# First cross attention: keys projected three batches ahead, tile sums on GpSimd

## The chip, the cores and the metric

The kernel runs on one core of one Trainium2 chip. The metric is device time in microseconds for one execution, the lower the better. The engines are PE (TensorE: matrix products, and the loading of their weights, PEld), DVE (VectorE), ACT (ScalarE), POOL (GpSimd) and SP (SyncE, which here issues DMAs). Each runs its own instructions in order and waits on semaphores for the others.

## The reference, cut to what matters

The model is a chain of four cross attentions and four feed-forward layers over x of 16 batches, 56 tokens, 128 channels, with a context of 16 batches of 1500 rows. The change touches the first cross attention alone: 16 heads of 8 channels.

```python
Q = (query @ Wq + bq).reshape(b, sq, H, HD).transpose(0, 2, 1, 3)
KV = (key_value @ Wkv + bkv).reshape(b, sk, 2, H, HD)
K, V = ...
scores = jnp.einsum('bhqd,bhkd->bhqk', Q, K) * scale
attn = jax.nn.softmax(scores, axis=-1)
out = jnp.einsum('bhqk,bhkd->bhqd', attn, V)
out = out.transpose(0, 2, 1, 3).reshape(b, sq, D)
return out @ Wo + bo
```

The softmax over 1500 keys needs the maximum of each row of scores, the exponentials, and their sum, by which the result is divided.

## The kernel before

`stage_narrow_attention` (from L848) is one stage of the program; each stage ends before the next begins. It handles the 16 batches one after another (n), and the 1500 keys of a batch in 12 tiles of 125 (k). A slot (n, k) is one tile; each engine has a function `run(n, k)` and goes through all slots in the same order, from n = -2 to 16, so that the order within a slot is written out by hand and all waits are semaphores.

What PE does in a slot, in this order:

- `score(n, k)` (L1048): four products, keys of the tile by the queries of four heads each, 125 x 896 scores in two PSUM banks. Slots alternate between two pairs of banks. For k = 0 it waits for `finish_max` of this batch. Keys and queries stand in SBUF as high, low and high parts in 96 rows, and 16 rows that subtract the row maximum.
- `make_k(n + 2, m)` (L1057) for k = 0, 2, 4: a third of the keys (500) of the batch two ahead, from the context `ct`.
- `make_v(n + 1, m)` (L1064) for k = 6, 8, 10: four tiles of v of the next batch. Keys and v share one PSUM bank.
- `maxima(n + 1, i)` (L1073): 24 products of 112 x 500 per batch in slots 0 to 9, three in slots 0, 2, 5 and 7, otherwise two, which yield the next batch's scores once more with queries on the partitions. They go to a ring of two PSUM banks, which `turn` and the output projection use as well.
- `turn(n + 1)` (L1081) for k = 11: turns the maxima over.
- `project` (L1104) for k = 10 of even batches from 2 on: the output projection of two batches.
- `apply(s - 1)` for the tile before: four products v by p (L1092) into the U bank and four products ones by p (L1095) into the other half of the same bank, which yield the sums of p over the keys.

ACT takes the exponential of a tile into one of three buffers p (`exponent`, L1146, which waits until the product three tiles back is done), copies the high part of keys (`high`, L1153), v (`copy_v`, L1160), and u with the sums at slot 1 (`copy_u`, L1168). DVE reads each product's maximum (`read_max`, L1210), makes the low part of keys (`low`, L1204), gathers the maxima in slot 9 and multiplies them into the queries' last 16 rows in slot 11 (`finish_max`, L1229), and in slot 1 divides u of the batch before (`normalise`, L1238 and L1242). In the prologue, slot 11 of n = -2, it has a block of its own, `finish_preparing` (L1254 to L1264). SP moves keys and queries of batch n + 2 with 24 DMAs in slot 5 (L998, L1005) and loads the context of n + 4 in slot 11 (L1010). `high` for m = 0 waits until the DMAs of the batch before have read its buffer. POOL only fills three buffers with ones at the start.

The ring, in order of use, is set by `take` ahead of the code: a product waits until the product two places before it has been read.

Of the kernel before, what the change touches and what calls it, by code (L numbers as in the profile page):

```python
# [17 lines left out]
F32 = mybir.dt.float32  # L18
# [12 lines left out]
KT = 125  # L31
# [816 lines left out]
def stage_narrow_attention(c, zt, scale):  # L848
# [17 lines left out]
    S_BANK, U_BANK, KV_BANK, RING_BANK = 0, 4, 5, 6  # L866
    MAX_SLOTS, Y_AT = 10, 10
    CHUNKS = [(hp, m) for hp in range(H // 2) for m in range(NCH)]
# [4 lines left out]
    def k_at(k):  # L873
        return k // 2 if k in (0, 2, 4) else None

    def v_at(k):
        return (k - 6) // 2 if k in (6, 8, 10) else None

# [7 lines left out]
    take(("bias",))  # L886
    for n in range(-2, B + 1):
        for k in range(NT):
            if k_at(k) is not None and 0 <= n + 2 < B:
                take(("k", n + 2, k_at(k)))  # L890
            if v_at(k) is not None and 0 <= n + 1 < B:
                take(("v", n + 1, v_at(k)))
            if 0 <= n + 1 < B:
                for i in max_at(k):
                    take(("max", n + 1, i))
                if k == NT - 1:
                    take(("turn", n + 1))
            if n >= 2 and n % 2 == 0 and k == Y_AT:
                take(("y", n // 2 - 1))

    def bank_of(key):
# [28 lines left out]
    with ExitStack() as st:  # L930
# [26 lines left out]
        max_parts = sb("max_parts", [TP, H])  # L957
        us = sb("us", [D, 2, QG])
        inverse = sb("inverse", [D, QG])
# [3 lines left out]
        def slots(run):  # L963

            for n in range(-2, B + 1):
                for k in range(NT):
                    run(n, k)

        with nc.Block() as block:
            @block.sync  # L970
            def _(sp):
# [16 lines left out]
                def run(n, k):  # L988
                    m = n + 2
                    if k == 5 and 0 <= m < B:  # L990
                        j = m % BUFS
# [3 lines left out]
                        for g in range(GR):  # L995
                            rows = slice(GH * 8 * g, GH * 8 * (g + 1))
                            for i, part in enumerate((k_high, k_low, k_high)):
                                sp.dma_start(keys[j][GH * 8 * i:GH * 8 * (i + 1), g, :].bitcast(F32),  # L998
                                             part[rows, :].bitcast(F32)).then_inc(sg[f"moved_{j}"], DMA)
                        if m in (0, 2):  # L1000
                            sp.wait_ge(sg["wide_made"], m + 2)
                        for g in range(GR):
                            rows = slice(GH * 8 * g, GH * 8 * (g + 1))
                            for i, wide in enumerate((wide_high, wide_high, wide_low)):
                                sp.dma_start(queries[j][GH * 8 * i:GH * 8 * (i + 1), g, :].bitcast(F32),  # L1005
                                             wide[rows, m, :, :].bitcast(F32).rearrange("p h q -> p (h q)")).then_inc(
                                    sg[f"moved_{j}"], DMA)
                    if k == 11 and BUFS <= n + 4 < B:
                        wait_read(sp, ("v", n + 4 - BUFS, NCH - 1))
# [5 lines left out]
            def moved(eng, n):  # L1015
                eng.wait_ge(sg[f"moved_{n % BUFS}"], 6 * GR * DMA * (n // BUFS + 1))

            @block.tensor
            def _(pe):
# [64 lines left out]
                def apply(s):  # L1084
# [6 lines left out]
                    for g in range(GR):  # L1091
                        pe.matmul(ps[32 * g:32 * (g + 1), U_BANK, 0:QG], v[n % 2][:, k, 32 * g:32 * (g + 1)],  # L1092
                                  p[s % P_BUFS][:, g * QG:(g + 1) * QG], start=(k == 0), stop=(k == NT - 1))
                    for g in range(GR):
                        last = pe.matmul(ps[32 * g:32 * (g + 1), U_BANK, QG:2 * QG], c.ones[0:KT, 0:32],  # L1095
                                         p[s % P_BUFS][:, g * QG:(g + 1) * QG], start=False, stop=(k == NT - 1),
                                         skip_group_check=True)
                    last.then_inc(sg["applied"], 1)

# [8 lines left out]
                def run(n, k):  # L1108
                    s = n * NT + k
                    if 0 <= n < B:  # L1110
                        score(n, k)
                    if k_at(k) is not None and 0 <= n + 2 < B:
                        make_k(n + 2, k_at(k))
                    if v_at(k) is not None and 0 <= n + 1 < B:
# [6 lines left out]
                    if n >= 2 and n % 2 == 0 and k == Y_AT:  # L1121
                        project(n // 2 - 1)
                    if 0 <= s - 1 < B * NT:
                        apply(s - 1)
# [5 lines left out]
            def _(act):  # L1130
# [10 lines left out]
                def exponent(s):  # L1141
                    act.wait_ge(sg["scored"], s + 1)
                    if s >= P_BUFS:
                        act.wait_ge(sg["applied"], s - P_BUFS + 1)
                    bank = S_BANK + 2 * (s % 2)
                    act.activation(two(p[s % P_BUFS][:]), halves(ps[0:KT, bank:bank + 2, :]), ACT.Exp,  # L1146
                                   scale=scale).then_inc(sg["exp_done"], 1)

                def high(n, m):
                    wait_filled(act, ("k", n, m))  # L1150
                    if m == 0 and n:
                        act.wait_ge(sg[f"moved_{(n - 1) % BUFS}"], 6 * GR * DMA * ((n - 1) // BUFS + 1))
                    act.activation(k_high[:, m * CH:(m + 1) * CH], ps[:, bank_of(("k", n, m)), 0:CH],  # L1153
# [10 lines left out]
                def copy_u(n):  # L1164
                    act.wait_ge(sg["applied"], NT * (n + 1))
                    if n:
                        act.wait_ge(sg["u_made"], n)
                    act.activation(us[:], ps[:, U_BANK, 0:2 * QG].rearrange("p (i c) -> p i c", i=2), ACT.Copy).then_inc(sg["u_read"], 1)  # L1168

                def run(n, k):  # L1170
                    if k == 1 and n >= 1:
                        copy_u(n - 1)
                    if 0 <= n < B:
                        exponent(n * NT + k)
                    if k_at(k) is not None and 0 <= n + 2 < B:
                        high(n + 2, k_at(k))
                    if v_at(k) is not None and 0 <= n + 1 < B:
# [6 lines left out]
            def _(pool):  # L1184
                for j in range(BUFS):
                    pool.memset(keys[j][PARTS:ROWS, :, :].bitcast(F32), 1.0).then_inc(sg["ones_made"], 1)

            @block.vector
            def _(dve):
# [44 lines left out]
                def normalise(n):  # L1234
                    dve.wait_ge(sg["u_read"], n + 1)
                    if n:
                        dve.wait_ge(sg["u_made"], n)
                    dve.reciprocal(inverse[:], us[:, 1, :]).then_inc(sg["inverted"], 1)  # L1238
                    dve.wait_ge(sg["inverted"], n + 1)
                    if n >= 2 and n % 2 == 0:  # L1240
                        wait_read(dve, ("y", n // 2 - 1))
                    dve.tensor_tensor(u_norm[:, :, (n % 2) * S:(n % 2 + 1) * S],  # L1242
                                      us[:, 0, :].rearrange("p (f q) -> p f q", q=S),
                                      inverse[:].rearrange("p (f q) -> p f q", q=S), ALU.mult).then_inc(sg["u_made"], 1)
# [23 lines left out]
                def run(n, k):  # L1268
                    if n == -2 and k == NT - 1:
                        finish_preparing()  # L1270
                    if 0 <= n + 1 < B:
                        for i in max_at(k):
                            read_max(n + 1, i)
                    if k_at(k) is not None and 0 <= n + 2 < B:
                        low(n + 2, k_at(k))
                    if 0 <= n + 1 < B:
                        if k == MAX_SLOTS - 1:
                            gather_max(n + 1)
                        if k == NT - 1:
                            finish_max(n + 1)  # L1280
                    if n >= 1 and k == 1:
                        normalise(n - 1)
# [1309 lines left out]
```

## Time and profile before

| | us |
|---|---|
| median of 3 runs | 3485.52 |
| lowest and highest | 3481.17, 3488.56 |
| the profiled execution | 3493.32 |
| its span, first to last instruction | 3491.5 |

The profiled execution is one execution with the hardware profiler on; all rows below come from it. Its time includes 1.8 us around the span. In a row of a timeline stand the start in us from the span's start, the duration, engine, line, operation, the tile written and the tiles read, and the number of instructions merged into the row; in square brackets the idle time of the engine just before it, and what ended it.

### The profile page before, as it was taken

How to read it: one execution, taken by the hardware profiler on the slowest of the kernel's cores; microseconds unless marked ns; L12 is line 12 of the kernel's file. 1: busy time of each engine (PE TensorE's matmuls, PEld its weight loads, DVE VectorE, ACT ScalarE, POOL GpSimd, SP SyncE). 2: the span in 40 equal slices, each digit the busy share in tenths (PEclk: the TensorE clock that was granted, in tenths of full speed). 3: DMA queues.
4: the chain of work that ended last, by engine and by line, in shares of the span. 5: the costliest groups of instructions: out<-in, count | busy, mean ns of one | idle time of the engine just before them, and what ended most of it. 6: DMA issues, size and time to landing. Idle time of an engine off the chain costs nothing. (4 is left out here: it accounts for less than half of the span.)

```text
span 3491.5 us, 54070 instructions
## 1 busy us (share of the span) xinstructions
PE 2908.4 (83%) x18577; PEld 2311.7 (66%) x18577; DVE 2224.9 (64%) x5961; ACT 1733.3 (50%) x3702; POOL 764.7 (22%) x567
## 2 busy tenths in 40 slices
PE   4899989688797869999999974397999999997286
PEld 2455555366565749999999973175788888886175
DVE  4556565353363458888888863515888888885864
ACT  1344444232132238888788741021777777774046
POOL 1000000110020021111111000003666666662061
PEclk9899999778877879999999986597999999998687
DMA  3343432002102341100111000026221121110085
GB/s 97 90 106 93 109 90 62 6 2 81 45 0 63 84 136 30 31 27 20 31 31 31 7 7 13 13 63 181 69 63 49 54 62 59 56 48 18 0 204 141
DMA packets 151629, 206.72 MB, mean 59 GB/s; under 512 B 18043, under 2 KB 119332, under 8 KB 150860
## 3 DMA queue, kind: packets, MB, share of 16 engines
q1 hardware_dynamic: 143180, 173.92, 18.1%
q0 software_dynamic: 8192, 29.48, 3.6%
q8 instruction: 148, 2.42, 0.3%
q14 instruction: 109, 0.89, 0.1%
HBM read 144.93 MB, written 16.06 MB: 46 GB/s over the span
## 5 line engine op out<-in xcount | busy, mean ns | idle before, releaser
L720 POOL TENSOR_TENSOR sb_p_a<-sb_side_rows,sb_mask_rows 112x500 f32<-112x500 f32 x384 | 504.8, 1354 | 708.0 <-DMA sb_mask_rows<-mask 519.5
L753 DVE TENSOR_TENSOR sb_pt_lo<-ps,sb_pt_hi 125x448 fp32r<-125x448 f32 x800 | 495.7, 620 | 244.8 <-ACT sb_pt_hi L659 243.3
L659 ACT ACTIVATE sb_pt_hi<-ps 125x448 fp32r<-125x448 f32 x800 | 433.0, 541 | 282.4 <-PE ps L518 280.5
L506 PE MATMUL ps<-sb_ct_hi,sb_q_hi 128*112 128x500 f32 (+2 forms) x896 | 381.2, 425 | 26.1 <-DVE sb_part_max L767 19.4
L1210 DVE TENSOR_REDUCE sb_part_max<-ps 112x1 f32<-112x500 f32 x384 | 244.8, 674 | 197.6 <-PE ps L1073 195.7
L507 PE MATMUL ps<-sb_ct_hi,sb_q_lo 128*112 128x500 f32 (+2 forms) x896 | 324.8, 363 | 0.0
L508 PE MATMUL ps<-sb_ct_lo,sb_q_hi 128*112 128x500 f32 (+2 forms) x896 | 324.8, 362 | 0.0
L1146 ACT ACTIVATE sb_p<-ps 125x896 f32<-125x896 f32 x192 | 176.1, 917 | 263.8 <-PE ps L1048 263.3
L535 PE MATMUL ps<-sb_pt_hi,sb_cn_hi 125*128 125x448 f32 x800 | 296.7, 371 | 0.3 <-DVE sb_pt_lo L753 0.3
L665 ACT ACTIVATE sb_p_a<-sb_p_a,sb_less_max 112x500 f32<-112x500 f32 x384 | 271.2, 706 | 47.1 <-DVE sb_less_max L772 47.1
L536 PE MATMUL ps<-sb_pt_hi,sb_cn_lo 125*128 125x448 f32 x800 | 292.4, 366 | 0.0
L537 PE MATMUL ps<-sb_pt_lo,sb_cn_hi 125*128 125x448 f32 x800 | 292.4, 366 | 0.0
L665 ACT ACTIVATE sb_p<-sb_p,sb_less_max 112x500 f32<-112x500 f32 (+1 forms) x384 | 277.4, 723 | 20.9 <-DVE sb_less_max L772 20.9
L767 DVE CUSTOM_DVE_ANT_0 sb_p<-ps,sb_zeros 112x390 f32<-112x390 f32 (+1 forms) x512 | 275.9, 553 | 1.6 <-PE ps L508 1.6
L518 PEld LDWEIGHTS ps<-sb_ident,sb_p_a 112*125 112x125 f32 x1536 | 222.4, 189 | 64.0 <-issue 40.0
L1414 POOL TENSOR_TENSOR sb_k_wide<-sb_k_t,sb_head_of 128x1792 f32<-128x1792 f32 x16 | 52.2, 3264 | 945.1 <-POOLq L1411 848.3
L518 PEld LDWEIGHTS ps<-sb_ident,sb_p 112*125 112x125 f32 x1664 | 239.3, 188 | 29.1 <-ACT sb_p L665 8.7
L767 DVE CUSTOM_DVE_ANT_0 sb_p_a<-ps,sb_p_a 112x500 f32<-112x500 f32 x384 | 255.7, 666 | 1.2 <-PE ps L508 1.1
L518 PE MATMUL ps<-sb_ident,sb_p_a 112*125 112x112 f32 x1536 | 229.5, 272 | 27.2 <-DVE sb_pt_lo L753 23.7
L518 PE MATMUL ps<-sb_ident,sb_p 112*125 112x112 f32 x1664 | 245.2, 269 | 2.1 <-ACT sb_p L665 1.7
L700 POOL TENSOR_TENSOR sb_rows_in<-sb_rows_in,sb_gb 125x512 f32<-125x512 f32 x48 | 62.0, 1291 | 804.2 <-ACT sb_rows_in L650 804.2
L1073 PE MATMUL ps<-sb_keys,sb_queries 96*112 96x500 f32 x384 | 156.9, 477 | 71.9 <-DVE sb_part_max L1210 37.7
(331 smaller groups left out, 5700.6 us busy)
## 6 DMA issues: line engine op xcount, KB each, us to landing
sb_keys<-sb_k_high SPq DMA_DIRECT2D x128, 187.5 KB, 3.8
sb_q_lo<-qk SPq DMA_DIRECT2D x32, 448.0 KB, 3.3
sb_w<-f_w SPq DMA_DIRECT2D x48, 256.0 KB, 3.6
sb_ct<-ctxT SPq DMA_DIRECT2D x16, 750.0 KB
sb_keys<-sb_k_low SPq DMA_DIRECT2D x64, 187.5 KB, 4.0
sb_context<-ctx SPq DMA_DIRECT2D x16, 750.0 KB
sb_rows_in<-ctx SPq DMA_DIRECT2D x16, 750.0 KB
sb_raw<-ctxT SPq DMA_DIRECT2D x16, 750.0 KB, 4.2
```

The source lines that it names most:

```text
L506: pe.matmul(out, q_hi[j][:, rows], ct_hi[j][:, k0:k0 + kn], start=True, stop=False)
L507: pe.matmul(out, q_lo[j][:, rows], ct_hi[j][:, k0:k0 + kn], start=False, stop=False)
L508: pe.matmul(out, q_hi[j][:, rows], ct_lo[j][:, k0:k0 + kn], start=False, stop=True).then_inc(sg["scored"], 1)
L518: last = pe.transpose(ps[0:KT, TURN_BANK + s % 2, r * TP:(r + 1) * TP], p[slot_of(g, r)][:, k * KT:(k + 1) * KT], c.ident[0:TP, 0:TP])
L535: pe.matmul(out, cn_hi[j][:, k, :], pt_hi[b][:], start=(k == 0), stop=False)
L536: pe.matmul(out, cn_lo[j][:, k, :], pt_hi[b][:], start=False, stop=False)
L537: pe.matmul(out, cn_hi[j][:, k, :], pt_lo[b][:], start=False, stop=(k == NT - 1)).then_inc(sg["applied"], 1)
L659: act.activation(pt_hi[b][:], ps[0:KT, TURN_BANK + s % 2, 0:QW], ACT.Copy).then_inc(sg["pt_high"], 1)
L665: act.activation(p[u][:, k0:k1], p[u][:, k0:k1], ACT.Exp, bias=less_max[:, u:u + 1], accum_out=part_sum[:, g % 2, r, j:j + 1]).then_inc(sg ...
L720: pool.tensor_tensor(p[slot_of(g, r)][:, k0:k1], side_rows[:, hp, k0:k1], mask_rows[:, k0:k1], ALU.add).then_inc(sg["biased"], 1)
L753: dve.tensor_tensor(pt_lo[b][:], ps[0:KT, TURN_BANK + s % 2, 0:QW], pt_hi[b][:].bitcast(F32), ALU.subtract).then_inc(sg["pt_low"], 1)
L767: dve.tensor_tensor_reduce(p[u][:, k0:k0 + kn], ps[0:TP, SCORE_BANK + q % SCORE_BANKS, 0:kn], added, scale, -3.0e38, ALU.add, ALU.max, par ...
```

## The change

The keys are projected for the batch three ahead, in tiles 7, 9 and 11 in place of two ahead in tiles 0, 2 and 4, so that the slots now start at n = -3; v is projected in tiles 0, 2 and 4 in place of 6, 8 and 10. SP moves keys and queries in tile 0 in place of 5 and loads the context in tile 5 in place of 11, and keys and queries have semaphores of their own. The ones products of each tile are gone. POOL sums up the twelve p of a batch with eleven adds of 125 x 896, and `exponent` also waits until POOL has read its buffer. One set of four ones products per batch (`add_up`) over that sum stands in tile 2 of the next batch and uses a bank of the ring. `copy_u` copies u alone; `normalise` moves from tile 1 to tile 2, after the reading of that tile's maxima, and takes the reciprocal from PSUM.

```diff
...
-    MAX_SLOTS, Y_AT = 10, 10
+    MAX_SLOTS, Y_AT, SUM_AT = 10, 10, 2
...
     def max_at(k):
...
     def k_at(k):
+        return (k - 7) // 2 if k in (7, 9, 11) else None
+
+    def v_at(k):
...
-
-    def v_at(k):
-        return (k - 6) // 2 if k in (6, 8, 10) else None
...
-    for n in range(-2, B + 1):
+    for n in range(-3, B + 1):
...
-            if k_at(k) is not None and 0 <= n + 2 < B:
-                take(("k", n + 2, k_at(k)))
+            if k_at(k) is not None and 0 <= n + 3 < B:
+                take(("k", n + 3, k_at(k)))
...
+            if n >= 1 and k == SUM_AT:
+                take(("sum", n - 1))
...
     def bank_of(key):
...
-        us = sb("us", [D, 2, QG])
+        p_sum = [sb(f"p_sum{j}", [KT, HQ]) for j in range(2)]
+        us = sb("us", [D, QG])
...
         def slots(run):
...
-            for n in range(-2, B + 1):
+            for n in range(-3, B + 1):
...
                 def run(n, k):
...
-                    if k == 5 and 0 <= m < B:
+                    if k == 0 and 0 <= m < B:
...
-                                             part[rows, :].bitcast(F32)).then_inc(sg[f"moved_{j}"], DMA)
+                                             part[rows, :].bitcast(F32)).then_inc(sg[f"keys_moved_{j}"], DMA)
...
                         for g in range(GR):
...
-                                    sg[f"moved_{j}"], DMA)
-                    if k == 11 and BUFS <= n + 4 < B:
+                                    sg[f"queries_moved_{j}"], DMA)
+                    if k == 5 and BUFS <= n + 4 < B:
...
             def moved(eng, n):
-                eng.wait_ge(sg[f"moved_{n % BUFS}"], 6 * GR * DMA * (n // BUFS + 1))
+                eng.wait_ge(sg[f"keys_moved_{n % BUFS}"], 3 * GR * DMA * (n // BUFS + 1))
+                eng.wait_ge(sg[f"queries_moved_{n % BUFS}"], 3 * GR * DMA * (n // BUFS + 1))
+
+            def adds_before(s):
+
+                n, k = divmod(s - 1, NT)
+                return (NT - 1) * n + max(k, 1)
...
             @block.tensor
             def _(pe):
...
                     for g in range(GR):
-                        pe.matmul(ps[32 * g:32 * (g + 1), U_BANK, 0:QG], v[n % 2][:, k, 32 * g:32 * (g + 1)],
-                                  p[s % P_BUFS][:, g * QG:(g + 1) * QG], start=(k == 0), stop=(k == NT - 1))
+                        last = pe.matmul(ps[32 * g:32 * (g + 1), U_BANK, 0:QG], v[n % 2][:, k, 32 * g:32 * (g + 1)],
+                                         p[s % P_BUFS][:, g * QG:(g + 1) * QG], start=(k == 0), stop=(k == NT - 1))
+                    last.then_inc(sg["applied"], 1)
+
+                def add_up(n):
+                    pe.wait_ge(sg["summed"], (NT - 1) * (n + 1))
+                    pe_takes(pe, ("sum", n))
                     for g in range(GR):
-                        last = pe.matmul(ps[32 * g:32 * (g + 1), U_BANK, QG:2 * QG], c.ones[0:KT, 0:32],
-                                         p[s % P_BUFS][:, g * QG:(g + 1) * QG], start=False, stop=(k == NT - 1),
-                                         skip_group_check=True)
-                    last.then_inc(sg["applied"], 1)
+                        last = pe.matmul(ps[32 * g:32 * (g + 1), bank_of(("sum", n)), 0:QG], c.ones[0:KT, 0:32],
+                                         p_sum[n % 2][:, g * QG:(g + 1) * QG], start=True, stop=True)
+                    filled(last, ("sum", n))
...
                 def project(t):
...
-                    if k_at(k) is not None and 0 <= n + 2 < B:
-                        make_k(n + 2, k_at(k))
+                    if k_at(k) is not None and 0 <= n + 3 < B:
+                        make_k(n + 3, k_at(k))
...
+                    if n >= 1 and k == SUM_AT:
+                        add_up(n - 1)
...
+                        act.wait_ge(sg["summed"], adds_before(s - P_BUFS + 1))
...
                 def high(n, m):
...
                     if m == 0 and n:
-                        act.wait_ge(sg[f"moved_{(n - 1) % BUFS}"], 6 * GR * DMA * ((n - 1) // BUFS + 1))
+                        act.wait_ge(sg[f"keys_moved_{(n - 1) % BUFS}"], 3 * GR * DMA * ((n - 1) // BUFS + 1))
...
-                    act.activation(us[:], ps[:, U_BANK, 0:2 * QG].rearrange("p (i c) -> p i c", i=2), ACT.Copy).then_inc(sg["u_read"], 1)
+                    act.activation(us[:], ps[:, U_BANK, 0:QG], ACT.Copy).then_inc(sg["u_read"], 1)
...
                 def run(n, k):
                     if k == 1 and n >= 1:
...
-                    if k_at(k) is not None and 0 <= n + 2 < B:
-                        high(n + 2, k_at(k))
+                    if k_at(k) is not None and 0 <= n + 3 < B:
+                        high(n + 3, k_at(k))
...
             def _(pool):
...
+                for n in range(B):
+                    total = p_sum[n % 2]
+                    for k in range(1, NT):
+                        s = n * NT + k
+                        pool.wait_ge(sg["exp_done"], s + 1)
+                        if k == 1:
+                            pool.wait_ge(sg["ones_made"], BUFS)
+                            if n:
+                                pool.wait_ge(sg["summed"], (NT - 1) * n)
+                            if n >= 2:
+                                wait_filled(pool, ("sum", n - 2))
+                            first = p[(s - 1) % P_BUFS]
+                        else:
+                            pool.wait_ge(sg["summed"], (NT - 1) * n + k - 1)
+                            first = total
+                        pool.tensor_tensor(total[:], first[:], p[s % P_BUFS][:], ALU.add).then_inc(sg["summed"], 1)
...
             @block.vector
             def _(dve):
...
                 def normalise(n):
-                    dve.wait_ge(sg["u_read"], n + 1)
+                    wait_filled(dve, ("sum", n))
...
-                    dve.reciprocal(inverse[:], us[:, 1, :]).then_inc(sg["inverted"], 1)
-                    dve.wait_ge(sg["inverted"], n + 1)
+                    was_read(dve.reciprocal(inverse[:], ps[:, bank_of(("sum", n)), 0:QG]), ("sum", n))
+                    wait_read(dve, ("sum", n))
+                    dve.wait_ge(sg["u_read"], n + 1)
...
-                                      us[:, 0, :].rearrange("p (f q) -> p f q", q=S),
+                                      us[:].rearrange("p (f q) -> p f q", q=S),
...
                 def add_y(t):
...
-                    if k_at(k) is not None and 0 <= n + 2 < B:
-                        low(n + 2, k_at(k))
+                    if k_at(k) is not None and 0 <= n + 3 < B:
+                        low(n + 3, k_at(k))
...
-                    if n >= 1 and k == 1:
+                    if n >= 1 and k == SUM_AT:
...
```

## Rows read from the trace of the kernel before

**Rows 1.** Busy us by stretch and engine, granted clock, DMA share, GB/s

```profile
290.00:324.00 34.00, 30.43 (x296) 17.60 (x295) 20.63 (x35) 14.98 (x20) 0.00 (x0) 1.00 0.44 104
...
440.00:448.00 8.00, 6.94 (x48) 3.55 (x47) 6.23 (x10) 2.95 (x5) 0.00 (x0) 0.79 0.20 83
...
504.00:516.00 12.00, 9.14 (x77) 4.72 (x77) 7.44 (x11) 5.31 (x7) 0.00 (x0) 1.00 0.25 80
...
576.00:588.00 12.00, 10.13 (x69) 5.33 (x70) 6.98 (x10) 2.53 (x4) 0.00 (x0) 0.72 0.01 4
```

**Rows 2.** PE's timeline through a tile with two maxima

```profile
306.17 0.69 PE L1048 MATMUL ps<-sb_queries,sb_keys 112*125 112x224 f32 x4
...
307.24 0.58 PE L1092 MATMUL ps<-sb_p,sb_v 125*32 125x224 f32 x8
...
307.64 0.56 PE L1095 MATMUL ps<-sb_p,sb_ones 125*32 125x224 f32 x8
...
308.13 0.69 PE L1048 MATMUL ps<-sb_queries,sb_keys 112*125 112x224 f32 x4
```

**Rows 3.** Timeline, tiles with three maxima and with a v projection

```profile
317.03 0.70 PE L1048 MATMUL ps<-sb_queries,sb_keys 112*125 112x224 f32 x4
...
318.00 1.93 DVE L1210 TENSOR_REDUCE sb_part_max<-ps 112x1 f32<-112x500 f32 x3
...
320.04 0.69 PE L1048 MATMUL ps<-sb_queries,sb_keys 112*125 112x224 f32 x4
...
321.87 1.26 DVE L1210 TENSOR_REDUCE sb_part_max<-ps 112x1 f32<-112x500 f32 x2 [1.95 <-PE ps L1073]
```

**Rows 4.** VectorE's timeline, first and last of the 16 `finish_max`

```profile
83.33 1.08 DVE L1229 TENSOR_TENSOR sb_queries<-ps,sb_negsel 16x896 fp32r<-16x896 f32 x1 [0.36 <-PE ps L1081]
...
609.04 1.08 DVE L1229 TENSOR_TENSOR sb_queries<-ps,sb_negsel 16x896 fp32r<-16x896 f32 x1 [1.33 <-PE ps L1081]
```

**Rows 5.** PE's timeline, first maxima of two batches

```profile
439.43 0.72 PE L1073 MATMUL ps<-sb_keys,sb_queries 96*112 96x500 f32 x2 [1.26 <-DMA sb_queries<-sb_wide_low]
...
508.61 0.71 PE L1073 MATMUL ps<-sb_keys,sb_queries 96*112 96x500 f32 x2 [1.25 <-DMA sb_queries<-sb_wide_low]
```

**Rows 6.** GpSimd's adds in other stages by line: duration ns min/median/max

```profile
L720 POOL TENSOR_TENSOR sb_p_a<-sb_side_rows,sb_mask_rows x384: 1225/1267/2155, 2403.3 to 3169.4; 112x500 f32<-112x500 f32 x192
...
L1414 POOL TENSOR_TENSOR sb_k_wide<-sb_k_t,sb_head_of x16: 3177/3183/3882, 672.5 to 1023.0; 128x1792 f32<-128x1792 f32 x16
```

**Rows 7.** Timeline, the end of a batch

```profile
300.07 1.08 DVE L1229 TENSOR_TENSOR sb_queries<-ps,sb_negsel 16x896 fp32r<-16x896 f32 x1 [2.22 <-PE ps L1081]
...
301.21 0.69 PE L1048 MATMUL ps<-sb_queries,sb_keys 112*125 112x224 f32 x4 [0.28 <-DVE sb_queries L1229]
```

**Rows 8.** Groups by line in the stage: busy us, mean ns, idle before

```profile
L1238 DVE RECIPROCAL sb_inverse<-sb_us 128x224 f32<-128x224 f32 x16 | 24.7, 1544 | 18.3 <-ACT sb_us L1168 18.3
...
L1242 DVE TENSOR_TENSOR sb_u_norm<-sb_us,sb_inverse 128x224 f32<-128x224 f32 x16 | 6.3, 392 | 0.5
```

**Rows 9.** Timeline of the prologue: VectorE, SP's queue, PE

```profile
37.94 3.42 DVE L1254 TENSOR_TENSOR sb_wide_high<-sb_q_high,sb_own_head 128x3136 fp32r<-128x3136 f32 x1
...
45.71 1.23 DVE L1264 TENSOR_TENSOR sb_x<-sb_x,sb_y_bias 112x1024 f32<-112x1024 f32 x1
...
47.05 0.97 SPq L998 DMA_DIRECT2D sb_keys<-sb_k_high  x1
...
57.55 1.18 PE L1073 MATMUL ps<-sb_keys,sb_queries 96*112 96x500 f32 x2 [17.38 <-DMA sb_queries<-sb_wide_low]
```

**Rows 10.** Timeline, a tile with a k projection

```profile
314.21 0.70 PE L1048 MATMUL ps<-sb_queries,sb_keys 112*125 112x224 f32 x4
...
315.79 0.59 ACT L1153 ACTIVATE sb_k_high<-ps 128x500 fp32r<-128x500 f32 x1
...
317.20 0.67 DVE L1204 TENSOR_TENSOR sb_k_low<-ps,sb_k_high 128x500 fp32r<-128x500 f32 x1
```

**Rows 11.** VectorE's timeline, the stage's last instruction

```profile
634.52 0.29 DVE L1248 TENSOR_TENSOR sb_x<-sb_x,ps 112x128 f32<-112x128 f32 x1 [2.14 <-PE ps L1104]
```

## Prediction

> **What bounds the kernel now.** The change touches one stage of many, the first cross attention, so I read the page's slices only to find it and went on to the busy time by stretch. A batch in the middle of the stage has PE busy 30.43 of 34 us at a granted clock of 1.00, VectorE 20.63, ScalarE 14.98 and GpSimd nothing [rows 1]: PE sets the pace. The timelines say how. PE takes one tile after another: scores, projections, maxima, the product with the previous tile's probabilities, the ones products. A plain tile with two maxima takes 1.96 us, of which the ones products are 0.49, from 307.64 to the next scores at 308.13 [rows 2]. A tile with three maxima takes 3.01, as the third waits until VectorE has read the first out of one of two banks [rows 3]. So PE is the bound with short waits on VectorE in between. From the last `finish_max` of the prologue to that of the last batch, 15 batches take 609.04 - 83.33 = 525.7 us [rows 4], 35.0 each: more than the undisturbed 34, because tile 0 waits for the keys and queries to land (1.26 and 1.25 us in two batches) [rows 5], and behind some of these waits the granted clock is at the lower level for a while: a mean of 0.79 over 8 us, 0.72 over 12 us, where the batch with the 1.25 us wait kept 1.00 [rows 1].
>
> **Ones products out, adds in.** Without them the next scores follow the product by its own 0.40 (307.24 to 307.64) and the 0.09 of changing over that now stands behind the ones: 0.40 saved in each tile [rows 2]. A plain tile becomes 1.56, one with three maxima 2.61. A v projection costs 0.86: VectorE's first read starts 0.97 after the scores without it, 1.83 with it [rows 3]. For a k projection I take the same.
>
> The sums now need 11 GpSimd adds of 125x896 a batch, which the trace doesn't show. Nearest rows: 112x500 with two SBUF inputs 1.27 us median, 128x1792 with two broadcast inputs 3.18, at most 3.88 [rows 6]. In proportion from 500: 2.27; on the line through 500 and 1792: 1.27 + 396 x 1.48 ns = 1.85. I take 2.05, nearer to the first kind's shape, and 0.1 for the wait of each add on the one before (a hop between engines takes 0.06: 301.15 to 301.21 [rows 7]). 11 x 2.15 = 23.7 us fit in a batch of 30; with three probability buffers an add has until the third exponential after its own. So in the middle of the stage they cost nothing; their cover is gone only in the last batch (below) or beyond 2.8 us an add.
>
> **New place of the sum.** `add_up` stands in tile 2 behind three maxima and takes a ring bank. It needs the second maximum's read: 1.83 + 1.29 + 0.06 = 3.18 after the tile's scores, then 0.40 for itself, 0.40 for the product, 0.09: tile 2 takes 4.07. The reciprocal (1.54 [rows 8]) starts when the sum is there, about 3.85, ends 1.3 into tile 3, and the second maximum of tile 3 waits for its bank: tile 3 takes 2.25 in place of 1.56. Queued behind it on VectorE are `u_norm` and the two reads, which tile 4's v projection covers.
>
> **Keys three ahead.** The keys' DMAs now start at tile 0 and have over a batch: in the prologue all 24 landed by 57.55, 19.5 us after their start at about 38 [rows 9]. The wait at tile 0 goes, and with it that cause of the lower clock. `high` of tile 7 waits for the 12 key transfers, between 10 (the last one issued) and 19.5 us after their start [rows 9], and comes 20 us after it (tiles 0 to 6, below, and 1.6); the `ct` load queued behind the 24 on SP is needed a batch later. Nothing is late there. But the k projection of tile 11 puts `low` ahead of `finish_max` on VectorE, and the next batch's first scores wait for `finish_max`. From the scores to the end of `high` it is 314.21 to 316.38 = 2.17 [rows 10]; then `low` 0.67, `finish_max` 1.08 [rows 7, 10], hops 0.16: tile 11 takes 4.1 us, more than two plain tiles. PE's own work there (scores, k projection, turn, product) ends at about 2.2: 1.9 us of idle in each of 13 batches.
>
> **The sum.** A batch in the middle: tile 0 2.61 + 0.86 = 3.47; 1: 1.7 (the copy of u now queues behind a v copy); 2: 4.07; 3: 2.25; 4: 1.56 + 0.86 = 2.42; 5: 2.61; 6: 1.56; 7: 3.47; 8: 1.56; 9: 2.42; 10: 1.1 (a plain tile less two maxima, an estimate); 11: 4.1. Together 30.7. Batch 0 has no sum before it: 29.4. Batches 13 and 14 project no keys: tiles 7 and 9 lose 0.86 each, tile 11 2.1: 26.9. Seven even batches add an output projection, as many products of 128 columns as a v projection: 0.86 each. 29.4 + 12 x 30.7 + 2 x 26.9 + 6.0 = 457.6, against 525.7: -68.
>
> Prologue. Now `finish_preparing` (37.94 to 46.94, 9.0 us) runs under the transfers [rows 9]. After, two `low`s of batch 1 stand ahead of it, and the first waits on `high`, which waits for the keys of batch 0. Their last DMA is issued by 48.0; all are down by 57.55; I take 51.5. Two rounds of `high` and `low` with a projection at the lower clock between them (0.65 + 0.73 + 1.7 + 0.65 + 0.73) reach 56.0, `finish_preparing` 65.0, the third `low` 65.7, a v projection at the lower clock 67.4: the first maxima come 9.9 us after the 57.55 of now. Tile 11 of this round gets its k projection, `high` and `low` ahead of `finish_max`: about 3 more. +13.
>
> Last batch. No maxima and no projections: it takes 610.12 to 634.81, 24.7 us with the epilogue [rows 4, 11]. Here GpSimd is the bound: some 3.5 us of the batch before's adds, 11 x 2.15, then sum, reciprocal, `u_norm`, projection and add, about 5: 32.2. +8.
>
> Clock. 1.9 us of idle in one piece is longer than the waits of 1.25 (clock kept) and 1.26 (clock lost) [rows 1, 5], but dense work stands on both sides, with no second wait close behind. I take half of 13 batches, at 2.0 us; the two rows give 8 x 0.21 = 1.7 and 12 x 0.28 = 3.4 us of clock. +13.
>
> -68 + 13 + 8 + 13 = -34. The profiled execution took 3493.3 in all (3491.5 span, 1.8 around it), 7.8 above the median of the runs shown; against the median, 3485.5 - 34 = 3452.
>
> **A rule weighed.** `u_norm` multiplies two SBUF tensors in 0.39 us [rows 8], with GpSimd idle beside it. The Trainium skill (SBUF — State Buffer, section Who interferes with whom) says that a VectorE instruction with two SBUF inputs contends with a GpSimd instruction that reads SBUF, and that who comes first blocks the other for the whole instruction. By the row the sum stays -34; by the rule it is the third rival's.
>
> **Rivals.** First, *the clock falls in every batch or in none*. For every: the idle of tile 11 is longer than any wait that cost the clock in these rows. Against: the batch with 1.25 kept it. All 13 at 3.4 us: 44 in place of 13, -3, no change (3482). None: -47 (3438).
>
> Second, on the other side, *GpSimd becomes the bound*. If an add takes d, 15 batches and the last need 13 + 176 x (d + 0.1) + 9, against 525.7 + 24.7 = 550.4 now: from d = 2.90 on the change is slower. For it: the slowest 112x500 add took 2.155 us [rows 6], which in proportion is 3.86. Against: its median is 1.27. At 3.2, 603 us: +53, 3538.
>
> Third, *`u_norm` is held up behind an add*, by up to 2.05 us. Tile 3's reads end later by so much, tile 4's second maximum comes at 2.85 in place of 1.54, 1.3 us a batch: 15 x 1.3 = 20, so -14 (3471). Against: the add is under way only two thirds of the time, and need not be in front.
>
> Fourth, *the key transfers aren't early enough* and the waits stay. Against: they begin some 18 us earlier in the batch and have 10 us to spare. Were a wait of 1.3 to stay in each batch: -16 (3470).
>
> **How the numbers follow.** Forecast, 0.55, own range 3440 to 3464 (adds at 1.85 to 2.27 move the last batch by 11 x 0.2 = 2, prologue bounds 48 and 57.55 by -4 and +6, clock by 6). Clock lost never 0.15, always 0.07; GpSimd the bound 0.07; `u_norm` held up 0.11; transfers late 0.05. Range 3432 to 3478: it leaves out the bound on GpSimd and most of "always". About 0.2%, 7 us, is what a measurement of this kernel can tell from none: faster 0.86, within 0.07, slower 0.07.
>
> **What would show it.** PE's score-to-score time of a plain tile at 1.56; no DMA wait in tile 0; an idle of PE near 1.9 us ahead of each batch's first scores, ended by `finish_max`, with `low` just before it; adds near 2.05; `finish_max` rows 31 us apart; the first maxima near 67; the last batch paced by GpSimd. Wrong would make it: adds beyond 2.8, a granted clock under 0.9 through the stage, or exponentials waiting for adds in the middle batches.

## The result, and the profile after

The changed kernel takes 3474.73 us (median of 13 runs, 3455.94 to 3480.04) against 3485.52 for the kernel before on the same chip (13 runs, 3471.88 to 3492.77): a ratio of 0.9962 [0.9947, 0.9976]. It is faster, but by 0.38% where 1% was forecast. The profiled execution took 3474.73 as well, with a span of 3472.7, 18.8 below the span before. Of these, 13.0 lie in this stage: it ended at 634.81 [rows 11] and ends now at 621.49 + 0.29 = 621.78. The other 5.8 lie behind it, in stages that the change doesn't touch. So the number to explain is -13.0 where -34 was worked out.

VectorE's timeline after gives the three sections of the stage (start, us, instruction): the first and the last `finish_max`, and the stage's last instruction.

```profile
94.19 1.08 DVE L1261 TENSOR_TENSOR sb_queries<-ps,sb_negsel 16x896 fp32r<-16x896 f32 x1
...
587.69 1.08 DVE L1261 TENSOR_TENSOR sb_queries<-ps,sb_negsel 16x896 fp32r<-16x896 f32 x1 [0.16 <-PE ps L1090]
...
621.49 0.29 DVE L1281 TENSOR_TENSOR sb_x<-sb_x,ps 112x128 f32<-112x128 f32 x1 [2.14 <-PE ps L1117]
```

Against [rows 4, 11] the prologue is 94.19 - 83.33 = 10.9 longer (13 in the sum), the last section 34.1 in place of 25.8, 8.3 longer (8 in the sum), and the 15 batches in between take 493.5 in place of 525.7: -32.2, where -68 and +13 of clock made -55. The whole miss is in the batches.

They are not all alike. From `finish_max` to `finish_max` they take 30.8, 32.4, 31.9, 35.2, 31.9, 31.0, 36.2, 31.0, 31.9, 35.3, 33.2, 34.7, 36.1, 28.8 and 33.0. Busy time by stretch, for three batches and for batches 1 to 12 together (us, then PE, PEld, VectorE, ScalarE, GpSimd busy with their counts, granted clock, DMA share, GB/s):

```profile
288.49:324.68 36.19, 32.50 (x215) 18.66 (x215) 21.46 (x36) 14.55 (x19) 23.90 (x12) 0.81 0.40 96
324.68:355.67 30.99, 26.42 (x207) 14.96 (x207) 21.45 (x35) 14.41 (x19) 21.89 (x12) 1.00 0.47 112
355.67:387.58 31.91, 27.20 (x215) 15.82 (x215) 21.36 (x36) 14.41 (x19) 24.22 (x12) 1.00 0.46 108
...
126.06:526.91 400.85, 347.54 (x2532) 201.45 (x2532) 255.53 (x414) 173.62 (x228) 277.43 (x133) 0.92 0.43 101
```

A batch at a granted clock of 1.00 takes 31.0 when odd and 31.9 when even. Seven of the twelve take 1.3 to 4.3 us more; the one of 36.19 stands at a mean of 0.81, with the same VectorE work as its neighbours.

The undisturbed batch shows the tile table of the prediction at work. PE's timeline, the scores of tiles 0 to 3, 6, 7, 11 and of the next tile 0:

```profile
324.74 0.70 PE L1057 MATMUL ps<-sb_queries,sb_keys 112*125 112x224 f32 x4 [1.89 <-DVE sb_queries L1261]
...
328.23 0.70 PE L1057 MATMUL ps<-sb_queries,sb_keys 112*125 112x224 f32 x4
...
329.94 0.69 PE L1057 MATMUL ps<-sb_queries,sb_keys 112*125 112x224 f32 x4
...
334.07 0.70 PE L1057 MATMUL ps<-sb_queries,sb_keys 112*125 112x224 f32 x4
...
341.45 0.70 PE L1057 MATMUL ps<-sb_queries,sb_keys 112*125 112x224 f32 x4
...
343.04 0.69 PE L1057 MATMUL ps<-sb_queries,sb_keys 112*125 112x224 f32 x4
...
351.68 0.70 PE L1057 MATMUL ps<-sb_queries,sb_keys 112*125 112x224 f32 x4
...
355.73 0.70 PE L1057 MATMUL ps<-sb_queries,sb_keys 112*125 112x224 f32 x4 [1.72 <-DVE sb_queries L1261]
```

Tile 0 takes 3.49 (3.47 in the sum), tile 1 1.71 (1.7), tile 2 with the new sum 4.13 (4.07), the plain tile 6 1.59 (1.56), tile 11 4.05 (4.1), and the idle ahead of the scores that `finish_max` releases is 1.89 and 1.72 in these two rows (1.9).

Where the clock goes is to be seen in the batch behind the one just shown, the first line the end of the batch before, the others stretches of 4 us from 387 on (columns as above):

```profile
379.00:387.00 8.00, 6.75 (x57) 3.76 (x51) 5.04 (x12) 3.97 (x6) 7.30 (x4) 1.00 0.00 1
387.00:391.00 4.00, 3.01 (x15) 1.95 (x15) 1.85 (x3) 0.92 (x1) 1.08 (x1) 0.76 0.82 171
391.00:395.00 4.00, 4.00 (x24) 1.84 (x23) 1.94 (x3) 1.76 (x3) 0.79 (x1) 0.50 0.99 225
395.00:399.00 4.00, 3.64 (x15) 2.92 (x15) 0.78 (x2) 1.51 (x2) 3.23 (x2) 0.50 0.92 191
399.00:403.00 4.00, 4.00 (x23) 2.10 (x23) 3.18 (x5) 0.49 (x1) 0.13 (x1) 0.53 0.19 51
403.00:407.00 4.00, 4.00 (x37) 2.69 (x36) 2.46 (x5) 2.15 (x4) 3.35 (x2) 1.00 0.25 48
```

The batch before ends at 1.00. PE then idles 1.89 us for `finish_max`, starts the scores at 387.64, and within some 2 us the clock falls to its lower level and stays there, with PE busy nearly all the time, until about 403. The batch that costs 36.2 shows the same from 288.5 to 304.

The last reading is by groups (line, engine, operation, count | busy us, mean ns of one | idle before):

```profile
L1218 POOL TENSOR_TENSOR sb_p_sum<-sb_p_sum,sb_p 125x896 f32<-125x896 f32 x160 | 335.1, 2094 | 73.2 <-ACT sb_p L1162 60.3 <-POOL sb_p_sum L1218 0.5
...
L1250 DVE CAST sb_max_hi<-sb_row_max 112x8 fp32r<-112x8 f32 x16 | 10.3, 641 | 0.5
...
L1275 DVE TENSOR_TENSOR sb_u_norm<-sb_us,sb_inverse 128x224 f32<-128x224 f32 x16 | 8.1, 509 | 0.6
...
L1252 DVE COPY sb_max_parts<-sb_max_hi 112x8 f32<-112x8 f32 x16 | 6.4, 400 | 0.6
```

An add takes 2.094 us (2.05 in the sum) and GpSimd waits for probabilities 60.3 us in all: it isn't the bound. But `u_norm`, 392 before [rows 8], takes 509 in the mean (one of the sixteen 2.26 us, the others 0.39), and the cast and the copy of eight elements in `gather_max`, 172 ns each before, take 641 and 400: the cast 0.72 in the middle batches, the copy 2.0 in batches 13 and 14. At the end of batch 13 that sets PE's pace (timeline, VectorE and PE):

```profile
552.03 0.17 DVE L1250 CAST sb_max_hi<-sb_row_max 112x8 fp32r<-112x8 f32 x1
552.24 2.00 DVE L1252 COPY sb_max_parts<-sb_max_hi 112x8 f32<-112x8 f32 x1
...
554.36 0.26 PE L1090 MATMUL ps<-sb_ident,sb_max_parts 112*16 112x112 f32 x1 [1.42 <-DVE sb_max_parts L1253]
```

### The profile page after: what moved, and what is told of

The parts are those of the page before. It is cut to its first block and busy times, and to the rows that moved or that the text cites. A ratio compares the mean times of both kernels' runs of the same rounds, so it can differ in the third digit from the quotient of the medians.

```text
span 3472.7 us, 51634 instructions
## 1 busy us (share of the span) xinstructions
PE 2883.3 (83%) x17169; PEld 2299.4 (66%) x17169; DVE 2239.3 (64%) x5961; ACT 1728.1 (50%) x3702; POOL 1134.1 (33%) x743
## 5 line engine op out<-in xcount | busy, mean ns | idle before, releaser
L1218 POOL TENSOR_TENSOR sb_p_sum<-sb_p_sum,sb_p 125x896 f32<-125x896 f32 x160 | 335.1, 2094 | 73.2 <-ACT sb_p L1162 60.3
L1082 PE MATMUL ps<-sb_keys,sb_queries 96*112 96x500 f32 x384 | 165.6, 495 | 38.2 <-DVE sb_part_max L1242 32.6
```

The lines of the kernel that those rows point to most:

```text
L1218: pool.tensor_tensor(total[:], first[:], p[s % P_BUFS][:], ALU.add).then_inc(sg["summed"], 1)
```

## The experiments

Theory: the keys' move leaves 1.89 us of PE idle at each batch's end, and behind it the clock falls; the adds' cost lies in the last batch and in small VectorE instructions that they hold up; the rest went as forecast. Rivals: the slow batches come from something else (transfers, GpSimd), or one half of the change is worth nothing. Ratios are against the kernel before, run on the same chip. Rows come from one profiled execution of each kernel; what follows this stage took between 2839.3 and 2856.7 us in them, though no edit touches it, so what an edit does is read from the stage's rows, and the whole time can differ from them by some us.

**Fill the idle.** Three sets of ones products, which nothing reads, behind the product of tile 11 in batches 0 to 12. No work is removed.

```diff
                     if 0 <= s - 1 < B * NT:
                         apply(s - 1)
+                    if k == NT - 1 and 0 <= n < B - 3:
+                        for _ in range(3):
+                            for g in range(GR):
+                                pe.matmul(ps[32 * g:32 * (g + 1), U_BANK, QG:2 * QG], c.ones[0:KT, 0:32],
+                                          p[(s - 1) % P_BUFS][:, g * QG:(g + 1) * QG], start=False, stop=False,
+                                          skip_group_check=True)
```

> The changed kernel, with three extra sets of ones products (about 1.5 us of PE work, into a part of a bank that nothing reads) behind the product of tile 11 in batches 0 to 12, where PE idled 1.89 us for finish_max. No wait is taken away. Theory clock: the idle lowers the granted clock in about half of the batches, which costs 3 to 4 us each; with the idle filled the clock stays at 1.00 and the 15 batches take about 467 us in place of 493.5, so the whole is some 27 us faster than the changed kernel (about 0.988 of the kernel before). Rival, lighter PE: the clock falls because each tile now holds less PE work; the 15 batches stay at 485 to 500 and the whole within 8 us of the changed kernel. Rival, GpSimd: the lost time is contention with the adds; nothing changes either, and batches at a granted clock of 1.00 don't exist or are no shorter than the others.

0.9882 [0.9839, 0.9925], 3448.92 us. Batches 1 to 12 alternate between 31.0 and 31.9 without an exception, at a clock of 1.00: 377.3 us where the changed kernel takes 400.85 (busy time by stretch).

```profile
132.20:509.49 377.29, 334.27 (x2820) 193.96 (x2820) 255.29 (x415) 172.95 (x228) 277.95 (x133) 1.00 0.46 108
```

288 matmul records more (2820 against 2532; a product here is two of them, as [rows 2] have eight for four products), and 23.6 us less. GpSimd, transfers and VectorE do what they did, so the rivals fall for these batches. All 15 take 477.3, where 467 was expected: batches 0 and 14, ahead of which nothing was filled, took 36.7 and 34.4 at mean clocks of 0.73 and 0.75.

**A third of it.** The same with one set in place of three, `range(1)`.

> As the run with the idle filled, with one set of four extra ones products (0.5 us) in place of three, so that some 1.4 us of idle stay ahead of each batch's first scores. With the key move alone 1.51 us of idle cost no clock in any batch. If the idle's length decides, the clock stays at 1.00 in batches 1 to 12 here too and they take 31.0 and 31.9 us. If the work around it decides (with the ones products kept, each tile holds 0.4 us more of it), some batches still lose 1.3 to 4.3 us, fewer than the 7 of 12 of the changed kernel.

0.9892 [0.98, 0.9984], from two runs. The clock stays at 1.00 in batches 1 to 12, 377.5 us; PE's busy time falls all the same, by the products that no longer run at the lower level. PE's waits in the stage (line waited for: us in all, times, longest), in the changed kernel and in this one:

```profile
PE ps L1057 <- DVE sb_queries L1261: 22.0, 13, 1.9
```

```profile
125.67:503.14 377.47, 325.29 (x2628) 187.77 (x2628) 255.17 (x415) 172.96 (x228) 277.77 (x133) 1.00 0.46 108
...
PE ps L1057 <- DVE sb_queries L1267: 17.4, 13, 1.5
```

An idle of 0.38 less in each of these batches brings back 23.4 us.

**`finish_max` ahead of `low`.** VectorE's order in tile 11 alone.

```diff
+                    if 0 <= n + 1 < B and k == NT - 1:
+                        finish_max(n + 1)
                     if k_at(k) is not None and 0 <= n + 3 < B:
                         low(n + 3, k_at(k))
...
-                        if k == NT - 1:
-                            finish_max(n + 1)
```

> The changed kernel, with finish_max ahead of low in VectorE's tile 11. Theory clock: tile 11 takes about 2.9 us in place of 4.1, 16 us over 13 batches, and with the idle down to some 0.7 us the clock stays up for another 25: 15 batches in about 455 us, the whole about 0.985 of the kernel before. Rival, lighter PE or GpSimd: only the 16 us, batches about 478, about 0.991. Rival, low is late next: the v projection of tile 0 waits for low, takes back what finish_max gave, batches about 490.

0.985 [0.9806, 0.9895], 3434.51 us. The idle is 0.66, the clock 1.00 in batches 1 to 12, which take 30.0 and 30.9: 1.0 less than the full-clock batch with the old order, besides the clock.

```profile
218.31 0.69 PE L1057 MATMUL ps<-sb_queries,sb_keys 112*125 112x224 f32 x4 [0.66 <-DVE sb_queries L1261]
```

**The keys' half alone.** The kernel before with the keys, v and their DMAs moved, the ones products left in.

```diff
     def k_at(k):
-        return k // 2 if k in (0, 2, 4) else None
+        return (k - 7) // 2 if k in (7, 9, 11) else None
 
     def v_at(k):
-        return (k - 6) // 2 if k in (6, 8, 10) else None
+        return k // 2 if k in (0, 2, 4) else None
...
-                    if k == 5 and 0 <= m < B:
+                    if k == 0 and 0 <= m < B:
...
-                    if k == 11 and BUFS <= n + 4 < B:
+                    if k == 5 and BUFS <= n + 4 < B:
```

> The move of the key and v projections and of the DMAs alone, with the ones products kept in each tile and no adds. From the tile lengths: 0.4 us a tile more than the changed kernel, less the 1.3 us that the sum costs in tiles 2 and 3: an undisturbed batch of about 34.5 (31.0 + 4.8 - 1.3), longer than the 33.4 of before; the prologue costs 11 us more, the last batch nothing. Theory clock: the idle in tile 11 is about 1.4 us and costs the clock in some batches, so 15 to 30 us slower than before (1.004 to 1.009). Rival, the move is a gain by itself because the waits for the DMAs and the lower clock behind them go: 0 to 10 us faster.

0.9973 [0.9956, 0.999], 3478.21 us: missed, and the rival's gain of 0 to 10 us met. The ones products of tile 11 fill the idle to 1.51, and no batch loses clock (PE's timeline; busy time of batches 1 to 12).

```profile
200.45 0.70 PE L1049 MATMUL ps<-sb_queries,sb_keys 112*125 112x224 f32 x4 [1.51 <-DVE sb_queries L1230]
...
131.40:545.16 413.76, 366.62 (x3588) 217.06 (x3588) 248.68 (x415) 175.16 (x228) 0.00 (x0) 1.00 0.42 99
```

So the move costs no clock by itself: the idle needs both halves to reach 1.89. The move gains 16 us in the batches (509.7) and pays most of it in the prologue (first `finish_max` at 95.82).

**The sums' half alone.** The changed kernel with keys two ahead, in the old tiles and with the old times of the DMAs.

```diff
     def k_at(k):
-        return (k - 7) // 2 if k in (7, 9, 11) else None
+        return k // 2 if k in (0, 2, 4) else None
 
     def v_at(k):
-        return k // 2 if k in (0, 2, 4) else None
+        return (k - 6) // 2 if k in (6, 8, 10) else None
...
-                    if k == 0 and 0 <= m < B:
+                    if k == 5 and 0 <= m < B:
...
-                    if k == 5 and BUFS <= n + 4 < B:
+                    if k == 11 and BUFS <= n + 4 < B:
```

> The sums on GpSimd alone, with keys two ahead and all projections and DMAs where they were before. The transfers start when low of tile 4 is done and land about 20 us later; tiles 5 to 11 are 0.4 us shorter each, so the wait in tile 0 grows by 2.8 us to some 3.5 and takes back most of the gain. Theory clock: a wait of 3.5 us lowers the clock in every batch, 3 to 4 us each; batches 34 to 36 us, and with 8 us more in the last batch the whole is 0 to 20 us slower than before (1.000 to 1.006). Rival, the ones products are worth their PE time: 0.4 us in 180 tiles less 8, about 60 us faster (0.983).

1.0107 [1.0066, 1.0148], 3529.21 us: slower by more than expected. Batches of 35.6 to 39.4 at a mean clock of 0.86 (busy time of batches 1 to 12, then PE's longest wait in them).

```profile
123.15:573.56 450.41, 371.76 (x2532) 207.74 (x2532) 260.40 (x415) 176.74 (x228) 279.83 (x134) 0.86 0.39 92
...
PE ps L1082 <- issue: 36.1, 12, 4.4
```

That wait, 3.0 a batch, is ahead of tile 0's first maxima, where the kernel before waits 1.26 for the keys and queries [rows 5]. The view names no releaser ("issue"); that it is the transfers again is read from their times: in the batch from 347 on the last of them is issued at 350.31, such a transfer lands 1.8 us later in the median, and PE starts at 352.22. With shorter tiles the same transfers have less time and come later than the work; the clock falls behind that. In the stage the halves alone are worth -4 and +45 us, both together -13: the move is what lets the removed products count.

**The prologue.** `finish_preparing` under the transfers again: `if n == -2 and k == 0: finish_preparing()` in place of `k == NT - 1`.

> The changed kernel, with finish_preparing in slot 0 of n = -2 in place of slot 11, so that VectorE does it under the transfers of batch 0's keys and ahead of the lows of batch 1. Theory queue: the first finish_max comes some 7 us earlier than in the changed kernel (about 87 in place of 94.2), and the whole is 7 us faster, 0.994 of the kernel before. Rival, the prologue is long because the keys of batch 1 wait for those of batch 0 to land and because of low in tile 11: the first finish_max stays at 92 or later.

0.9912 [0.9889, 0.9936], more than the 0.994 expected. The first `finish_max` comes 8.55 us earlier, at 85.64, while the batches lose clock as before: 491.9 in all, six of batches 1 to 12. The stage ends 9.2 earlier; what the whole gains beyond that lies outside the stage.

**The last batch's adds on VectorE.** GpSimd's loop ends at `range(B - 1)`.

```diff
+                    if n == B - 1 and k >= 1:
+                        add_last(k)
```

Here `add_last` makes the same add, of the same operands, on VectorE.

> The changed kernel, with the eleven adds of the last batch on VectorE, which has little else to do there. Theory GpSimd: the last batch is paced by 2.1 us adds; on VectorE one takes 1.1 us, so from the last finish_max to the end of the stage it takes about 23 us in place of 34, the whole 10 us faster than the changed kernel, 0.993 of the kernel before. Rival, the exponentials and products set the pace of the last batch: no more than 3 us.

0.9912 [0.9892, 0.9931], where 0.993 was expected. From the last `finish_max` to the end it takes 24.05 in place of 34.1. In the profiled execution the stage is only 3.8 shorter, as the batches took 500.6: six of batches 1 to 12 lost the clock, and batches 0 and 13 ran at means of 0.73 and 0.79. An add costs VectorE 1.09 us (group by line):

```profile
L1286 DVE TENSOR_TENSOR sb_p_sum<-sb_p_sum,sb_p 125x896 f32<-125x896 f32 x10 | 10.9, 1091 | 1.0 <-ACT sb_p L1162 0.2
```

**Other instructions in place of the copies.** With `finish_max` ahead of `low`, both eight-element copies become maxima over one element.

```diff
-                    dve.tensor_copy(max_hi[:], row_max[:]).then_inc(sg["max_hi"], 1)
+                    dve.tensor_reduce(max_hi[:], row_max[:].unsqueeze(2), X, ALU.max).then_inc(sg["max_hi"], 1)
...
-                    dve.tensor_copy(max_parts[:, 0:H // 2], max_hi[:].bitcast(F32))
+                    dve.tensor_reduce(max_parts[:, 0:H // 2], max_hi[:].bitcast(F32).unsqueeze(2), X, ALU.max)
```

> The run with finish_max first, with the two copies of 8 elements in gather_max made as maxima over one element each. Theory held copies: these copies take 0.68 and 0.42 us on the mean in place of 0.17 because GpSimd's adds hold them up, in batch 13 one took 2 us. As reductions they take 0.17 each; batches 13 and 14 (29.1 and 33.7 us) take 27 and 29, the others 0.2 less, the whole 8 to 11 us faster than the run with finish_max first (about 0.982 of the kernel before). Rival, any small VectorE instruction is held up: no change.

0.9857 [0.9836, 0.9878], no gain over the 0.985 without this edit: missed. It is the rival's result but not its reason, as not every small instruction is held up. The reductions take 0.16, but the subtraction behind them then takes the wait (VectorE and GpSimd at the end of batch 13):

```profile
519.44 0.16 DVE L1250 TENSOR_REDUCE sb_max_hi<-sb_row_max 112x8 fp32r<-112x8 f32 x1
519.63 0.16 DVE L1252 TENSOR_REDUCE sb_max_parts<-sb_max_hi 112x8 f32<-112x8 f32 x1
519.71 1.91 DVE L1253 TENSOR_TENSOR sb_max_parts<-sb_row_max,sb_max_hi 112x8 f32<-112x8 f32 x1
...
512.79 13.25 POOL L1218 TENSOR_TENSOR sb_p_sum<-sb_p_sum,sb_p 125x896 f32<-125x896 f32 x6 [0.51 <-ACT sb_p L1162]
```

Batch 13 stays at 29.1, and batches 1 to 12 at 30.1 and 30.9: there the hold-up is covered. Batch 14 takes 30.0 for 33.7, at a mean clock of 0.94 for 0.80; its subtraction was held up as well (1.96), so the edit isn't shown to be the reason. What a subtraction in another form would give wasn't tried.

**All four.** `finish_max` first, `finish_preparing` early, the last adds on VectorE, reductions for copies.

> finish_max first, finish_preparing early, the last batch's adds on VectorE and the copies as reductions, all together on the changed kernel. If the four losses are apart from each other, they add up: 40 + 7 + 10 + 9 us faster than the changed kernel, about 3408 us, 0.977 of the kernel before. If the clock is what a part of them won (an earlier start makes other stretches thinner), some 15 us less: 0.981.

0.9808 [0.9792, 0.9823], 3421.18 us, the fastest version here. Against the changed kernel the profiled stage is 56.4 shorter, 6.4 of it in the prologue, 40.1 in the batches and 10.0 in the last section. The sum of the parts, 0.977, isn't reached; the 8 to 11 us that the reductions were credited with and didn't give are most of the difference of 13. The number is that of the expectation's other case, a lower clock elsewhere (0.981), but not for that reason: batches 1 to 12 run at 1.00 and take 366.05, as with `finish_max` first alone (366.02).

The last four runs (the prologue, the last adds, the reductions, all four) were made on one chip: the two that keep the idle of 1.89 lose the clock in six of batches 1 to 12 each, the two with `finish_max` first in none.

## Why the prediction was right and wrong

*Ones products, adds, place of the sum: right.* Table and rows agree within 0.06 a tile. Most tiles are 0.01 to 0.06 longer than worked out, though, which makes 31.0 of the 30.7: batches 1 to 12 at full clock take 377.5 where the sum has 373.6, +3.9. What lengthens them wasn't traced. Batch 0 took 30.8 for 29.4, +1.4, at a mean clock of 0.92, not traced either.

*Keys three ahead: right.* No batch after the prologue waits in tile 0 for a DMA, the idle of tile 11 is there at 1.89, and the run with the old order of the keys shows what the wait would have been (3.0 a batch).

*Prologue and last batch: right,* 10.9 for 13 and 8.3 for 8, both shown by undoing their cause (8.55 us come back, 6.4 in the run with all four, and 10.0).

*Clock: the step that failed by its size.* "I take half of 13 batches, at 2.0 us" met the count, 7 of batches 1 to 12 here and 6 in each of the two other profiled kernels with the same idle; as a halving between one row each way, that was in part luck. The price was wrong: 400.85 - 377.5 = 23.4 us, 3.3 each and up to 4.3, where 13 stood in the sum: +10.4 (the other two lost 22.0 and 19.5). The argument "dense work stands on both sides" was no protection: behind the idle PE was busy nearly throughout, at the lower level, for some 13 us. Of its two prices, 1.7 and 3.4 [rows 1], the higher was the right one, and the stretch that gave it stands behind a wait of 1.58, longer than the 1.25 and 1.26 that the prediction set beside it (PE's timeline of the kernel before):

```profile
576.78 0.71 PE L1073 MATMUL ps<-sb_keys,sb_queries 96*112 96x500 f32 x2 [1.58 <-DMA sb_queries<-sb_wide_low]
```

Runs with an idle of up to 0.8, 0.7 and 1.5 in this place, which lost no clock in batches 1 to 12, show that this idle is the cause there. Why the same 1.89 costs the clock in some batches and not in others isn't shown.

Batch 14, which the term didn't count, adds 4.3 us of clock. It took 33.03 at a mean of 0.84 in the changed kernel, 30.2 at 0.94 in the run with the prologue early, and 28.77 at 1.00 in the run with all four, where an instruction of `gather_max` is held up nearly as long, 1.93 us (busy time by stretch, the changed kernel and the last of these):

```profile
554.66:587.69 33.03, 29.22 (x213) 17.96 (x216) 20.89 (x33) 12.91 (x16) 23.01 (x12) 0.84 0.00 0
```

```profile
512.46:541.23 28.77, 24.85 (x213) 14.99 (x215) 20.78 (x32) 12.69 (x16) 23.01 (x12) 1.00 0.00 1
```

What brings the clock down in batch 14 in the one and not in the other isn't shown.

*A term that was left out.* The prediction asked whether an add would hold up `u_norm`, gave it 0.11, and looked no further along VectorE. One `u_norm` of sixteen lost 1.9, in the last section and at no cost (34.1 there, 34.4 with the reductions, where all took 0.39); the cast in `gather_max` lost some 0.55 in the middle batches, under cover; the copy behind it lost 1.8 in batches 13 and 14, which have no k projection there. These two batches took 61.9 for 54.7, +7.2: 4.3 of it is the clock above, and 2.9 is left, 1.9 of that in batch 13, which ran at 1.00. The third rival's mechanism is thus real, at another place. The Trainium skill (SBUF — State Buffer, section Who interferes with whom) counts copies and casts under some conditions, and instructions with two SBUF inputs, as those that can contend with GpSimd, and excludes reductions; this case agrees, with copies at 2.00 us, a subtraction at 1.91 and reductions at 0.16.

1.4 + 3.9 + 10.4 + 7.2 = 22.9 in the batches, less 2.1 of the prologue and with 0.3 of the last section, makes the 21 between -34 and -13. The clock is 14.7 of it.

*Rivals.* GpSimd is not the bound: the adds are far from 2.90, and exponentials waited for them three times in the stage, 3.9 us in all. The transfers were early enough. "The clock falls in every batch" (-3) had nearly the right price and not the count. Nearest to the -13 of the stage was the third, -14, by luck: it had `u_norm` cost 1.3 us in each batch, where it cost none.

## What to carry to other kernels

A stretch of PE idle that a change leaves at one place is to be costed at the time the clock then takes to come back, from the longest such row rather than the nearest; a few tenths of idle less (another order on the engine that releases PE, or products that nothing reads) were worth 23 us here, more than the 13 that the whole change gained in its stage. When an idle engine is given work in SBUF, go through every instruction that the neighbouring engine runs beside it, the tiny ones ahead of a release first. And a saving in one engine's tiles shortens the time that transfers have: cost it together with the move of their start.

## What was not expected of the hardware

48 or 144 products more (96 or 288 records) made batches 1 to 12 some 23 us shorter, as the granted clock then stayed at 1.00 (0.92 without them). A copy of eight elements, 172 ns in the two kernels without GpSimd's adds, took 2.00 us beside these adds of 2.094. An add of 125x896 from SBUF takes GpSimd 2.094 and VectorE 1.091 us.
